# Transposes of the second-last tile into another buffer, and quantising factors as a minimum

### What does this kernel compute?

```python
def _rmsnorm(x, g):
    return g * (x * rsqrt(mean(x * x) + 1e-8))
def _act_quant(x):
    scale = 127.0 / clip(max(abs(x)), 0.0001, None)
    return clip(round(x * scale), -128, 127) / scale
def _ternary_quant(w):
    s = mean(abs(w))
    return round(tanh(w / (s + 1e-8))) * arctanh(s)
def _linear_bit(x, w, g):
    return einsum(_act_quant(_rmsnorm(x, g)), _ternary_quant(w))

x = x + cross_attention(_layernorm(x), ctx, mask)
y = _layernorm(x)
h = silu(_linear_bit(y, w1, g1)) * _linear_bit(y, w2, g2)
x = x + _linear_bit(h, w3, g3)
```

### Which lines change?

The second-last tile's transposes write q3L, a view of the first g3 buffer gh0, and not q3T, so they no longer wait for the third-last tile's down product. Both quantising factors are formed as the minimum of QMAX over the peak and a root that holds the constant of the floor; before, the peak was multiplied by the root, raised to the floor, inverted and multiplied by the root again. In stage a the product of peak and root goes to GpSimd, as part of `stage_a_worth`, and `am`, `ak` and `aa` have four buffers each. The value `asq` is a power of -2 in place of a scaled square, so that the root of stage h holds the up scale, and the product `hkk` is gone. The second coefficient is clamped from below, and the coefficients hold new constants.

```diff
+AF_TOP = ACT_MAX_FLOOR / QMAX
+HF_ONE = QMAX * QUANTUM
+HF_TOP = ACT_MAX_FLOOR / HF_ONE
+W_LEAST = 1e-15
...
+        q3L = gh0[:, 0:H // 2].bitcast(F16).rearrange("p (k q) -> p k q", q=P)
...
-            transpose_3(NT - 2, 0)
-            transpose_3(NT - 2, 1, made=s_c3_dve)
+            for h in range(NHALF):
+                if h == 0:
+                    sp.wait_ge(s_c3_made, NHALF * (NT - 2) + 1)
+                else:
+                    sp.wait_ge(s_c3_dve, 1)
+                sp.dma_start_transpose(q3L[:, h * HB:(h + 1) * HB, :], c3[:, h * HALF:(h + 1) * HALF])\
+                    .then_inc(s_q3_in[h], 16)
...
             def stage_a_root(t, z):
...
+                nc.gpsimd.tensor_scalar(avk[:, :], avs[:, :], (1.0 + RMS_EPS) / D * AF_TOP ** 2, RMS_EPS * LN_EPS * AF_TOP ** 2,
...
-                if later(t):
-                    pool.wait_ge(s_a_f, 2 * t)
-                nc.gpsimd.tensor_tensor(ak[:, :], avk[:, :], mhalf[:, 0:1], ALU.pow).then_inc(s_a_k, 1)
+                if later(t, NZ):
+                    pool.wait_ge(s_a_f, 2 * (t - NZ + 1))
+                nc.gpsimd.tensor_tensor(ak[z][:, :], avk[:, :], mhalf[:, 0:1], ALU.pow).then_inc(s_a_k, 1)
+            def stage_a_peak(t, z):
+                pool.wait_ge(s_a_am, t + 1)
+                pool.wait_ge(s_a_k, t + 1)
+                pool.nop(nofuse=True)
+                nc.gpsimd.tensor_scalar(aa[z][:, :], am[z][:, :], ak[z][:, :], QMAX, ALU.mult, ALU.max).then_inc(s_a_max, 1)
+                pool.wait_ge(s_a_max, t + 1)
             def stage_a_worth(t, z):
-                pool.wait_ge(s_a_max, 2 * (t + 1))
+                stage_a_peak(t, z)
...
-                pool.nop(nofuse=True)
-                nc.gpsimd.tensor_scalar(asq[z][:, :], asc[z][:, 1:2], asc[z][:, 1:2], 1.0 / H, ALU.mult, ALU.mult)\
-                    .then_inc(s_a_sq, 1)
+                nc.gpsimd.tensor_tensor(asq[z][:, :], asc[z][:, 1:2], mtwo[:, :], ALU.pow).then_inc(s_a_sq, 1)
...
             def stage_h_root(t, z):
-                nc.gpsimd.tensor_scalar(hve[:, :], hs1[:, :], asq[z][:, :], RMS_EPS, ALU.mult, ALU.add).then_inc(s_h_ve, 1)
+                pool.wait_ge(s_a_sq, t + 1)
+                pool.nop(nofuse=True)
+                nc.gpsimd.tensor_scalar(hve[:, :], hs1[:, :], HF_TOP ** 2 / H, asq[z][:, :], ALU.mult, ALU.add).then_inc(s_h_ve, 1)
                 pool.wait_ge(s_h_ve, t + 1)
+                if later(t):
+                    pool.wait_ge(s_h_a, t)
...
             def arctanh_choice(i, n):
+                if i == 1:
+                    step(nc.gpsimd.tensor_scalar(r, lns[:, 0, cols], high[:, cols], r, ALU.mult, ALU.add))
+                    nc.gpsimd.tensor_scalar(wc[:, cols], r, W_LEAST, 0.0, ALU.max, ALU.add).then_inc(s_coef_ready, 1)
...
             def stage_a_factor(t, z):
                 dve.wait_ge(s_a_am, t + 1)
+                nc.vector.reciprocal(ar[:, :], am[z][:, :]).then_inc(s_a_r, 1)
+                dve.wait_ge(s_a_r, t + 1)
                 dve.wait_ge(s_a_k, t + 1)
-                for i in range(2):
-                    nc.vector.tensor_scalar(aa[q][:, i:i + 1], am[:, i:i + 1], ak[:, :], ACT_MAX_FLOOR, ALU.mult, ALU.max)\
-                        .then_inc(s_a_max, 1)
-                dve.wait_ge(s_a_max, 2 * (t + 1))
-                nc.vector.reciprocal(ar[:, :], aa[q][:, :]).then_inc(s_a_r, 1)
-                dve.wait_ge(s_a_r, t + 1)
                 for i in range(2):
-                    nc.vector.tensor_scalar(af[:, i:i + 1], ar[:, i:i + 1], ak[:, :], QMAX, ALU.mult, ALU.mult)\
+                    nc.vector.tensor_scalar(af[:, i:i + 1], ar[:, i:i + 1], QMAX, ak[z][:, :], ALU.mult, ALU.min)\
                         .then_inc(s_a_f, 1)
...
-            def stage_h_factor(t, z, q, shared=True):
+            def stage_h_factor(t, q, shared=True):
+                dve.wait_ge(s_h_max, t + 1)
+                nc.vector.reciprocal(hr[:, :], hm1[:, :]).then_inc(s_h_r, 1)
+                dve.wait_ge(s_h_r, t + 1)
                 dve.wait_ge(s_h_k, t + 1)
-                nc.vector.tensor_scalar(hkk[:, :], hk[:, :], asc[z][:, 1:2], None, ALU.mult).then_inc(s_h_kk, 1)
-                dve.wait_ge(s_h_kk, t + 1)
-                dve.wait_ge(s_h_max, t + 1)
-                nc.vector.tensor_scalar(ha[q][:, :], hm1[:, :], hkk[:, :], ACT_MAX_FLOOR, ALU.mult, ALU.max).then_inc(s_h_a, 1)
-                dve.wait_ge(s_h_a, t + 1)
-                nc.vector.reciprocal(hr[:, :], ha[q][:, :]).then_inc(s_h_r, 1)
-                dve.wait_ge(s_h_r, t + 1)
                 if shared and later(t):
                     dve.wait_ge(s_c3_made, NHALF * t)
-                nc.vector.tensor_scalar(hf[:, :], hr[:, :], hkk[:, :], QMAX * QUANTUM, ALU.mult, ALU.mult)\
-                    .then_inc(s_h_f, 1)
+                nc.vector.tensor_scalar(hf[:, :], hr[:, :], HF_ONE, hk[:, :], ALU.mult, ALU.min).then_inc(s_h_f, 1)
+                nc.vector.tensor_scalar(ha[q][:, :], hm1[:, :], hk[:, :], HF_ONE, ALU.mult, ALU.max).then_inc(s_h_a, 1)
...
-            down(t - 1, 0, 3, bank=R[0])
+            down(t - 1, 0, 3, bank=R[0], src=q3L)
             turn_3(0)
-            down(t - 1, 3, 1, bank=R[0])
+            down(t - 1, 3, 1, bank=R[0], src=q3L)
```

More of the change, by code:

```diff
@@ L105, in bit_ffn_xattn @@
         mhalf = sb("mhalf", [P, TPB])
+        mtwo = sb("mtwo", [P, 1])
         ones = sb("ones", [P, P])
@@ L129, in bit_ffn_xattn @@
         avk = sb("avk", [P, 1])
-        ak = sb("ak", [P, 1])
         ga = sb("ga", [P, 2, D])
-        am = sb("am", [P, 2])
-        aa = [sb(f"aa{i}", [P, 2]) for i in range(4)]
         ar = sb("ar", [P, 2])
@@ L136, in bit_ffn_xattn @@
         NZ = 4
+        ak = [sb(f"ak{i}", [P, 1]) for i in range(NZ)]
+        am = [sb(f"am{i}", [P, 2]) for i in range(NZ)]
+        aa = [sb(f"aa{i}", [P, 2]) for i in range(NZ)]
         asc = [sb(f"asc{i}", [P, 2]) for i in range(NZ)]
@@ L153, in bit_ffn_xattn @@
         hk = sb("hk", [P, 1])
-        hkk = sb("hkk", [P, 1])
         ha = [sb(f"ha{i}", [P, 1]) for i in range(2)]
@@ L267, in bit_ffn_xattn @@
         s_h_k = sem("h_k")
-        s_h_kk = sem("h_kk")
         s_h_a = sem("h_a")
@@ L354, in transpose_12, with transpose_3 @@
                 sp.dma_start_transpose(q12T[q][:, :, :], c12[:, :]).then_inc(s_q12_in, 16)
-            def transpose_3(t, h, made=None):
-                sp.wait_ge(s_c3_made if made is None else made, NHALF * t + h + 1 if made is None else 1)
+            def transpose_3(t, h):
+                sp.wait_ge(s_c3_made, NHALF * t + h + 1)
                 sp.nop(nofuse=True)
@@ L437, in _ @@
             nc.gpsimd.memset(mhalf[:, :], -0.5).then_inc(s_const_mhalf, 1)
+            nc.gpsimd.memset(mtwo[:, :], -2.0).then_inc(s_const_mhalf, 1)
             pool.wait_ge(s_ident_zero, 1)
@@ L440, in _ @@
                                     pattern=[[-1, P]], channel_multiplier=1).then_inc(s_ident_f, 1)
-            pool.wait_ge(s_const_mhalf, 1)
+            pool.wait_ge(s_const_mhalf, 2)
             def attention_mean(a):
@@ L477, in stage_a_mean, with stage_a_root @@
                 nc.gpsimd.tensor_scalar(anm[:, :], x1sum[:, j:j + 1], -1.0 / D, 0.0, ALU.mult, ALU.add).then_inc(s_a_nm, 1)
-            def stage_a_root(t):
+            def stage_a_root(t, z):
                 pool.wait_ge(s_a_vs, t + 1)
                 pool.nop(nofuse=True)
-                nc.gpsimd.tensor_scalar(avk[:, :], avs[:, :], (1.0 + RMS_EPS) / D, RMS_EPS * LN_EPS,
+                nc.gpsimd.tensor_scalar(avk[:, :], avs[:, :], (1.0 + RMS_EPS) / D * AF_TOP ** 2, RMS_EPS * LN_EPS * AF_TOP ** 2,
                                         ALU.mult, ALU.add).then_inc(s_a_vk, 1)
                 pool.wait_ge(s_a_vk, t + 1)
-                if later(t):
-                    pool.wait_ge(s_a_f, 2 * t)
-                nc.gpsimd.tensor_tensor(ak[:, :], avk[:, :], mhalf[:, 0:1], ALU.pow).then_inc(s_a_k, 1)
+                if later(t, NZ):
[7 more added lines that the diff above has]
+                pool.wait_ge(s_a_max, t + 1)
             def stage_a_worth(t, z):
-                pool.wait_ge(s_a_max, 2 * (t + 1))
+                stage_a_peak(t, z)
                 if later(t, NZ):
@@ L496, in stage_a_worth @@
                 pool.wait_ge(s_a_sc, t + 1)
-                pool.nop(nofuse=True)
-                nc.gpsimd.tensor_scalar(asq[z][:, :], asc[z][:, 1:2], asc[z][:, 1:2], 1.0 / H, ALU.mult, ALU.mult)\
-                    .then_inc(s_a_sq, 1)
+                nc.gpsimd.tensor_tensor(asq[z][:, :], asc[z][:, 1:2], mtwo[:, :], ALU.pow).then_inc(s_a_sq, 1)
             def stage_a_worth_gate(t):
-                pool.wait_ge(s_a_max, 2 * (t + 1))
+                stage_a_peak(t, t)
                 pool.nop(nofuse=True)
@@ L512, in stage_a_worth_value @@
                 pool.wait_ge(s_a_scv, t + 1)
-                pool.nop(nofuse=True)
-                nc.gpsimd.tensor_scalar(asq[t][:, :], asc[t][:, 1:2], asc[t][:, 1:2], 1.0 / H, ALU.mult, ALU.mult)\
```

(64 more changed lines are left out.)

### What did one profiled run look like?

How to read it: one execution, slowest core, us unless ns; L and a number is a source line. 1 busy time by engine, 2 the same in 40 slices (tenths; PEclk the granted TensorE clock), 3 DMA queues, 4 the chain that set the end, 5 groups by cost and what they waited for, 6 DMA issues and landing times.

```text
span 444.5 us, 8267 instructions
## 1 busy us (share of the span) xinstructions
PE 399.4 (90%) x1870; PEld 178.8 (40%) x1870; DVE 404.4 (91%) x931; ACT 344.7 (78%) x618; POOL 338.4 (76%) x525
## 2 busy tenths in 40 slices
PE   8424695999999999999999999999999999999986
PEld 8101241334444443444344444444344434444433
DVE  5599799899999999999999999999999999999884
ACT  3678779786998689877988699868987796777651
POOL 0149888987878887878878787888788887888850
PEclk9755887999999999999999999999999999999999
DMA  6989861654774557734593477554774425354522
GB/s 263 400 300 368 296 188 24 154 94 112 188 174 100 119 117 188 179 80 106 161 204 80 111 184 179 97 118 107 191 183 76 114 57 113 83 113 98 113 66 79
DMA packets 110360, 66.41 MB, mean 149 GB/s; under 512 B 100736, under 2 KB 100864, under 8 KB 106752
## 3 DMA queue, kind: packets, MB, share of 16 engines
q1 hardware_dynamic: 110336, 66.14, 57.6%
HBM read 33.10 MB, written 8.39 MB: 93 GB/s over the span
## 4 chain that ended last, share of the span: by engine, by line
PE 55%; DVE 18%; issue 9%; ACT 8%; POOL 6%; DVEq 1%; DMA 1%; ACTq 0%; SPq 0%; POOLq 0%
PE S L1264 31%; PE DN L1297 16%; DVE hm L960 3%; PE R L1243 3%; DVE stageB L954 3%; ACT prob L671 2%; ACT L671 2%; POOL stageB L534 2%; PE DN L1305 2%; DVE wabs L1000 2%; DVE X L994 2%; ACT stageB L716 1%; POOL ser L563 1%; ACT junk_x L694 1%; DVE X L912 1%
## 5 line engine op out<-in xcount | busy, mean ns | idle before, releaser
L534 POOL TENSOR_TENSOR stageB<-stageB,g3b 128x512 f32<-128x512 f32 x127 | 163.1, 1292 | 32.2 <-DVE stageB L954 27.2
L1264 PE MATMUL S<-W2q,q12T 128*128 128x512 f16 x512 | 135.0, 387 | 6.0 <-DVE W2q L1029 3.6
L1264 PE MATMUL S<-W1q,q12T 128*128 128x512 f16 x512 | 134.9, 387 | 2.0 <-DVE W1q L1029 1.1
L1297 PE MATMUL DN<-W3q,stageB 128*128 128x512 f16 x496 | 122.1, 380 | 0.6 <-DVE X L994 0.3
L724 ACT ACTIVATE sg<-S,asc 128x512 f32<-128x512 f32 x128 | 87.0, 682 | 23.4 <-PE S L1264 19.7
L954 DVE TENSOR_TENSOR stageB<-sg,S 128x512 f32<-128x512 f32 x128 | 85.7, 675 | 5.9 <-ACT sg L724 4.3
L960 DVE TENSOR_REDUCE hm<-stageB 128x1 f32<-128x512 f32 x127 | 85.5, 674 | 0.1
L1264 PEld LDWEIGHTS S<-W2q,q12T 128*128 128x128 f16 x512 | 50.0, 99 | 71.5 <-DVE stageB L954 7.2
L1264 PEld LDWEIGHTS S<-W1q,q12T 128*128 128x128 f16 x512 | 48.9, 99 | 70.1 <-ACT sg L724 10.3
L731 ACT ACTIVATE junk<-stageB 128x1024 bf16<-128x1024 f32 x64 | 67.3, 1052 | 9.6 <-DVE stageB L954 9.5
L1297 PEld LDWEIGHTS DN<-W3q,stageB 128*128 128x128 f16 x496 | 48.0, 98 | 59.1 <-issue 1.6
(11 more groups left out here) (125 smaller groups left out, 425.5 us busy)
## 6 DMA issues: line engine op xcount, KB each, us to landing
X<-in_x SPq DMA_DIRECT2D x8, 1024.0 KB, 6.1
out_x<-X SPq DMA_DIRECT2D x32, 256.0 KB, 2.8
xTs<-in_xT SPq DMA_DIRECT2D x7, 1024.0 KB, 7.1
X<-in_w1T SPq DMA_DIRECT2D x4, 1024.0 KB, 10.5
stageB<-in_w2T SPq DMA_DIRECT2D x4, 1024.0 KB, 18.7
X<-in_w3T SPq DMA_DIRECT2D x4, 1024.0 KB, 9.1
ctxr<-in_ctx SPq DMA_DIRECT2D x16, 128.0 KB, 3.0
ctxc<-in_ctx SPq DMA_DIRECT2D x8, 128.0 KB, 4.4
```

The lines of the kernel that those rows point to most:

```text
L534: nc.gpsimd.tensor_tensor(gh[q][:, part], hp[:, part], g3b[:, part], ALU.mult).then_inc(s_gh_made, 1)
L1264: mm = nc.tensor.matmul(bank[n % 2][:, :], q12T[q][:, i * KD + k, :], w[:, n, k, :], start=(k == 0), stop=(k == KD - 1))
L1297: mm = nc.tensor.matmul(bank[:, :], q3T[:, k, :], W3q[:, k, :], start=(k == 0), stop=(k == KH - 1))
```

### How long did it take before?

| what | before |
|---|---|
| median of 3 runs | 446.84 us (446.73 to 447.83) |
| profiled execution, its own time | 446.26 us |
| its span | 444.5 us |
| TensorE matmul busy | 399.4 us (90%) |
| VectorE busy | 404.4 us (91%) |
| ScalarE busy | 344.7 us (78%) |
| GpSimd busy | 338.4 us (76%) |
| chain that ended last | PE 55%, DVE 18%, issue 9%, ACT 8%, POOL 6% |

### Faster or slower?

The kernel needs nearly the same time, 0.43% less.

| what | before | after |
|---|---|---|
| median | 446.72 us (445.86 to 447.83, 10 runs) | 444.65 us (443.98 to 445.92, 10 runs) |
| ratio | | 0.9957, 95% interval 0.9946 to 0.9968 |
| profiled execution, its own time and span | 446.26, 444.5 us | 444.06, 442.3 us |
| VectorE busy | 404.4 us | 382.3 us |
| GpSimd busy | 338.4 us | 358.3 us |

A forecast was written before the change was run, and what follows sets the result against it. The prediction took TensorE as all but full in the steady stretch (58.90 of 60 us busy). End -1.5, steady stretch -1.5 and start +1.2 summed to -1.8 us, so 445.0 us, range 443.0 to 447.3 us.

The forecast's parts named there:

- the end: Last tiles: TensorE's 1.51 us idle before the second-last down product goes, as its transposes get their own target; -1.5 us.
- the last tile's factor must keep pace: Kernel's end: the last tile's factor loses two dependent VectorE steps of about 0.2 us each, so it should keep pace.
- The steady stretch: Middle tiles: VectorE loses about 0.5 us per tile, 15 us in all; little reaches the end, put down as -1.5 us.
- The step that failed: Steady stretch: peak products of 0.32 us and one 0.20 us step per tile summed as VectorE relief, part reaching the end.
- something that GpSimd had room for: Steady stretch: GpSimd takes the peak product, 0.27 us and its wait, and a power, but is busy only 48.96 of 60 us.
- The start: From 40 to 83 us: waits run mainly through GpSimd, which gets near 3 us more work, partly with slack; +1.2 us.
- The prediction's worst case: Whole kernel: all 3 us of GpSimd's start work reaches TensorE, steady stretch gains nothing, only the end's 1.5 us returns; 448.4 us.

### Why was the prediction right in its time, and where its reasons failed?

The kernel took 444.65 us where 445.0 us was predicted, within the range of 443.0 to 447.3 us.

**The main cause is the end.** Of the 2.07 us gained, 1.59 us by the traces come from the second-last tile's transposes, which write a buffer of their own and so no longer wait for the third-last tile's down product. The prediction gave this -1.5 us. TensorE's idle time of 1.51 us in front of the second-last down product is gone. With the transposes alone the kernel was 0.98 us faster (ratio 0.9978, 0.9969 to 0.9987); with the factors alone 0.50 us by the medians, with an interval that includes no change (ratio 0.9992, 0.9981 to 1.0003). By the traces the end was 1.00 us shorter with the transposes alone, 0.06 us with the factors alone and 1.59 us with both, so 0.5 us of it needs both. The prediction had said that the last tile's factor must keep pace and would, being shorter by two dependent steps of about 0.2 us. Three steps left the path, as the reciprocal no longer waits for the root either: from the root's end to the values it is 0.36 us in place of 1.08 us. Two steps, about 0.4 us, would have fallen short, as the old factor made TensorE go on 0.59 us later.

**The steady stretch** was put at -1.5 us. Measured: five batches of 48.21 us became one of 47.72 us and four of 47.98 us, -1.45 us, and the last eight tiles but the end took 0.31 us more, which stays unexplained, so -1.14 us. That VectorE would be relieved and that little of it would reach the end was right: VectorE was busy 12.9 us less from 150 to 390 us (229.26 against 216.34 us), and 13.5 us more went into waits of its gate for ScalarE (16.5 against 3.0 us).

That its size came close is in part luck, as the 1.5 us were set down as a guess and not worked out.

**The step that failed** is what lies under that term: the prediction took the relief as a sum of small steps of which a part comes through. It is not additive. With stage a's factor put back to the old order the kernel took 451.33 us, with stage h's put back 452.34 us, and with both factors new but stage a's peak product on VectorE behind the factor 449.48 us, all slower than the 446.4 us of before. What they share is that VectorE's two gain instructions of stage a, 128x512 each, meet GpSimd's product of stage h: a pair that takes 1.42 us alone takes up to 2.5 us there, and the mean of one gain is 1153 to 1237 ns in place of 913 ns. That this is the cause was tried on the first of them: with a wait that holds GpSimd's product until the gains are done, 451.33 us fell to 445.92 us.

Why the change as a whole escapes this is seen but not shown. GpSimd's new work in stage a (in one tile 0.30, 0.40 and 0.94 us) stands in front of that product, and three of four pairs of gains get past it. The prediction saw in that work only something that GpSimd had room for. But the kernel with stage h's factor put back has the same work there, and its pairs all take 2.43 us or more, so the order comes from where both engines happen to stand. Nor does the conflict explain the 0.23 us a batch that the change gained: when it was taken away in the changed kernel too, nothing more was won (444.62 us, 47.97 us a batch). Which part of the two factors brings that gain was not separated.

**The start** was put at +1.2 us for some 3 us of new work on GpSimd, and the trace shows +0.94 us up to the third batch; TensorE waits 1.9 us there for VectorE's gate, which it did not before. But that GpSimd forms the products of peak and root, which the prediction counted first, is not what makes it late: with those of the first four tiles back on VectorE the stretch was no shorter (94.47 against 94.35 us). Whether it is the three powers, the clamp or the order was not tried. The prediction's worst case, 448.4 us, adds up to 448.3 us from its own terms.

The trace of after is 2.21 us shorter than that of before up to the last result. Of this, 0.42 us lies in front of TensorE's first context transposes, where nothing is changed; that point lies anywhere from 7.56 to 9.12 us in ten traces.

### What carries over to other kernels?

Price the last tiles apart from the rest: an idle time of TensorE there that came from a buffer still being read was returned in full, once the next input of the chain was ready too. A variant with that part alone showed that this second condition cost 0.6 us when it was not met. Where VectorE and GpSimd are both nearly full, a change of some tenths of a microsecond on one can move which of their large instructions meet. So compare the duration of the instructions that were not touched, before and after, and try the parts of a change together as well as singly. A wait that makes GpSimd's product come behind VectorE's gains takes the order out of chance: it won 5.4 us where they met and nothing where most of them did not.

### What did the runs show of the hardware?

VectorE's gain, with two inputs in SBUF, is held up by a GpSimd instruction that reads SBUF. Started 0.16 us after the start of such a product of 1.27 us, the pair ended 1.21 us after the product's end, where it needs 1.42 us alone: it lost 0.90 of the 1.11 us that the product still ran. In the kernel before, a pair started 0.81 us behind lost 0.24 of 0.46 us. A pair that started 0.48 us ahead of the product took 2.43 us, so the product can come in between its two instructions. VectorE's gate product, with one input in PSUM, kept its mean of 674 to 678 ns in before, after and the three slower kernels, and the mean of GpSimd's product went only from 1279 to at most 1326 ns. The Trainium skill, "SBUF — State Buffer", section "Who interferes with whom", says that a DVE instruction with two SBUF inputs contends with a GpSimd instruction that reads SBUF and that the one that is second waits for the first; the trace agrees to about 0.2 us.

Small GpSimd instructions stretch as well: the power on 128x1 took 0.55 us by itself and 0.94 us in places where it ran beside VectorE's gains, so that the power for stage a's root had a mean of 918 ns before and of 553 ns after, where the new power for `asq` has 784 ns. Two batches with one and the same program differed by 0.9 us, with no difference on record but how the engines entered them: 47.72 us for the first batch behind the start of the changed kernel, 48.63 us for that of the kernel with the first four products moved, and 47.98 us for all later ones of both. VectorE's gains took 5.66 us in the first and 6.68 us in the second.
